# A two-layer vision tower: another order of every engine's work in a round, and another for its last round

## The diff under test

The same functions are called with the same arguments, in other orders on PE, ACT, POOL and DVE, in the loop and in the last round. In the last round the number of `warm` products goes from 36 to 30, and they stand elsewhere. SP, the experts and the arithmetic are untouched. The core of the diff:

```diff
 # PE, round_
                 q(*b0)
                 if C:
                     turn_x(2, *c0)
+                q(*b1)
+                if C:
                     turn_x(2, *c1)
                     qkv1(*c0)
                     qkv1(*c1)
-                q(*b1)
+                k(*b0)
                 if C:
                     turn_qk1(*c0)
-                k(*b0)
+                k(*b1)
                 if C:
                     s1(*c0)
                     turn_qk1(*c1)
-                k(*b1)
+                v(*b0)
...
-                s(*b1)
+                turn_x(0, *a1)
+                proj(*b0)
                 qk0(*a0)
-                if C:
-                    router(*c0)
-                turn_x(0, *a1)
-                if C:
-                    router(*c1)
-                s0(*a0)
                 qk0(*a1)
                 if C:
                     pe.wait_ge(S["rlg"], c0[1])
                 v0_(*a0)
-                turn_p(*b0)
+                s0(*a0)
+                turn_p(*b1)
                 s0(*a1)
                 if C:
                     pe.wait_ge(S["rlg"], c1[1])
                 v0_(*a1)
-                pv(*b0)
-                turn_p(*b1)
                 o0(*a0)
+                pv(*b1)
+                o0(*a1)
                 if C:
                     ranks(i - 1)
-                o0(*a1)
-                pv(*b1)
-                proj(*b0)
                 proj(*b1)
                 turn_x(1, *a0)
                 turn_x(1, *a1)
 # POOL, round_
+                root_q(*b0)
                 if C:
                     rotate(*c0)
                     rotate(*c1)
-                residual(i, *b0)
+                root_q(*b1)
                 if C:
                     centre(*c0)
+                    square(*c0)
                     centre(*c1)
...
-                root_q(*b0)
-                if C:
                     shift(*c1)
-                root_q(*b1)
+                residual(i, *b0)
+                residual(i, *b1)
 # DVE, round_, the end
+                retained(i + 1, *a0)
+                retained(i + 1, *a1)
                 if C:
                     next_base(i - 1, 0)
+                stats_of(i + 1, 1)
...
+                norm(i + 1, 1, 0)
+                projected(i, *b1)
+                norm(i + 1, 1, 1)
 # PE, last: the latent attention of c ahead of k of b, fewer warm products
                 q(*b0)
+                pe.wait_ge(S["xnT1"], b0[1])
+                qkv1(*c0)
+                pe.wait_ge(S["xnT1"], b1[1])
+                qkv1(*c1)
                 pe.wait_ge(S["h2"], c1[1] + 2)
                 q(*b1)
...
                 pe.wait_ge(S["sub"], b0[1])
-                warm('00')
-                pe.wait_ge(S["p1T"], c0[1])
-                pv1(*c0)
                 warm('00')
                 pe.wait_ge(S["p1T"], c1[1])
                 pv1(*c1)
-                warm('01')
-                pe.wait_ge(S["sub"], b1[1])
-                warm('10')
-                warm('11')
                 pe.wait_ge(S["om"], 3 * c0[1])
                 turn_om(*c0)
-                turn_p(*b0)
+                warm('00')
...
+                pe.wait_ge(S["sub"], b1[1])
+                turn_p(*b1)
```

More of the change, by code:

```diff
@@ L914, in round_ @@
                     turn_qk1(*c1)
-                k(*b1)
+                v(*b0)
                 if C:
                     s1(*c1)
-                    turn_p1(*c0)
-                v(*b0)
-                if C:
-                    turn_p1(*c1)
-                    pv1(*c0)
                 v(*b1)
                 if C:
-                    turn_om(*c0)
-                    pv1(*c1)
-                    out1(*c0)
+                    turn_p1(*c0)
+                    turn_p1(*c1)
                 turn_q(*b0)
                 if C:
+                    pv1(*c0)
+                turn_q(*b1)
+                turn_k(*b0)
+                if C:
+                    pv1(*c1)
+                turn_k(*b1)
+                if C:
+                    turn_om(*c0)
+                s(*b0)
+                if C:
                     turn_om(*c1)
+                    out1(*c0)
                     out1(*c1)
@@ L937, in round_ @@
                 tok(i + 1, 1)
-                turn_q(*b1)
-                turn_k(*b0)
+                turn_p(*b0)
                 if C:
                     turn_x(3, *c0)
-                turn_k(*b1)
-                s(*b0)
+                s(*b1)
                 if C:
                     turn_x(3, *c1)
-                turn_x(0, *a0)
-                s(*b1)
-                qk0(*a0)
+                pv(*b0)
                 if C:
                     router(*c0)
+                    router(*c1)
+                turn_x(0, *a0)
                 turn_x(0, *a1)
-                if C:
-                    router(*c1)
-                s0(*a0)
+                proj(*b0)
+                qk0(*a0)
                 qk0(*a1)
@@ L1013, in last @@
                 turn_qk1(*c0)
+                pe.wait_ge(S["cq"], b1[1])
+                k(*b1)
+                pe.wait_ge(S["q1T"], c0[1])
+                s1(*c0)
                 pe.wait_ge(S["ck"], b0[1])
                 v(*b0)
-                pe.wait_ge(S["q1T"], c0[1])
-                s1(*c0)
                 pe.wait_ge(S["ck"], b1[1])
@@ L1024, in last @@
                 turn_q(*b0)
+                pe.wait_ge(S["sub1"], c0[1])
+                turn_p1(*c0)
                 pe.wait_ge(S["v"], b1[1])
@@ L1030, in last @@
                 turn_k(*b0)
-                pe.wait_ge(S["sub1"], c0[1])
-                turn_p1(*c0)
+                pe.wait_ge(S["p1T"], c0[1])
+                pv1(*c0)
                 pe.wait_ge(S["qT"], b1[1])
@@ L1058, in last @@
                 turn_om(*c1)
+                turn_p(*b0)
+                pe.wait_ge(S["omT"], c1[1])
+                out1(*c1)
+                pe.wait_ge(S["sub"], b1[1])
+                turn_p(*b1)
                 pe.wait_ge(S["pT"], b0[1])
                 pv(*b0)
-                turn_p(*b1)
-                pe.wait_ge(S["omT"], c1[1])
-                out1(*c1)
                 pe.wait_ge(S["pT"], b1[1])
@@ L1094, in last @@
                 turn_qk1(*b0)
+                warm('01')
+                warm('11')
+                pe.wait_ge(S["q1T"], b0[1])
+                ranks(i - 1)
+                warm('11')
+                warm('10')
                 pe.wait_ge(S["rope"], b1[1])
@@ L1097, in last @@
                 turn_qk1(*b1)
[L1098 to L1102, removed]
                 pe.wait_ge(S["rank"], i)
@@ L1252, in round_ @@
                 if C:
-                    qk_t1(*c1)
-                    expo(pr1, "sub1", "ex1", *c0)
+                    qk_t1(*c0)
                 copy_heads(768, "ck", 0)
                 square(sqk, "psum_k", "sqk", *b1)
+                if C:
+                    qk_t1(*c1)
                 copy_heads(768, "ck", 1)
                 if C:
+                    expo(pr1, "sub1", "ex1", *c0)
+                values(*b0)
+                if C:
                     expo(pr1, "sub1", "ex1", *c1)
+                values(*b1)
+                if C:
                     p_t(pT1, 2, "psum_p1T", "p1T", *c0)
                     p_t(pT1, 2, "psum_p1T", "p1T", *c1)
-                values(*b0)
+                affine(qT, 0, "psum_qT", "qT", *b0)
+                gate_exp(i)
+                affine(qT, 0, "psum_qT", "qT", *b1)
+                affine(kT, 2, "psum_kT", "kT", *b0)
                 if C:
                     om_t(*c0)
-                values(*b1)
+                    om_t(*c1)
+                affine(kT, 2, "psum_kT", "kT", *b1)
+                expo(pr, "sub", "ex", *b0)
                 if C:
[L1267 to L1272, removed]
+                    router_row(i - 1, *c0)
+                p_t(pT, 0, "psum_pT", "pT", *b0)
                 if C:
                     x_t(3, *c0)
-                x_t(0, *a0)
-                if C:
                     x_t(3, *c1)
[L1278 to L1285, removed]
                 o_t(*b0)
                 if C:
+                    router_row(i - 1, *c1)
+                x_t(0, *a0)
+                expo(pr, "sub", "ex", *b1)
+                x_t(0, *a1)
+                qk_t0(*a0)
+                qk_t0(*a1)
+                p_t(pT, 0, "psum_pT", "pT", *b1)
+                if C:
                     router_exp(i - 1)
-                p_t(pT, 0, "psum_pT", "pT", *b1)
                 o_t(*b1)
@@ L1304, in last @@
                 c0, c1 = two(i - 1)
+                x_t(2, *c0)
+                x_t(2, *c1)
                 square(sqq, "psum_q", "sqq", *b0)
@@ L1323, in last @@
                 affine(kT, 2, "psum_kT", "kT", *b0)
+                expo(pr1, "sub1", "ex1", *c1)
                 affine(kT, 2, "psum_kT", "kT", *b1)
-                expo(pr1, "sub1", "ex1", *c1)
-                p_t(pT1, 2, "psum_p1T", "p1T", *c0)
+                p_t(pT1, 2, "psum_p1T", "p1T", *c1)
                 expo(pr, "sub", "ex", *b0)
```

(210 more changed lines are left out.)

42 lines of the change are left out of this document (12 added, 30 removed).

## The program it belongs to

```python
h = patches @ W + b                                      # 16x16 patches, 768 -> 192
h = h + retention(layernorm(h))                          # decay mask, no softmax
h = h + gated_12_head_attention(layernorm(h))            # 12 heads of 64, q and k normalised, gates from a top 2
h = h + latent_attention(layernorm(h))                   # 12 heads of 16, rotary, k = v, v normalised
h = h + mixture_of_experts(layernorm(h))                 # 16 experts, 2 for each token, 192 -> 768 -> 192
```

## Where the time went without the edit

| | |
|---|---|
| median of 3 runs | 714.9 us (712.1 to 716.52) |
| the profiled execution | 713.67 us, span 712.0 us, mean granted clock 0.959 |
| busy, share of the span | PE 629.9 us (88%), DVE 428.0 (60%), ACT 332.0 (47%), POOL 297.2 (42%) |
| 241 to 294 us, a stretch of the loop | PE busy 50.41 of 53 us, DVE 38.56, ACT 23.92, POOL 26.98, clock 1.00 |
| 400 to 500 us, the last round and the first gathers | PE busy 76.81 of 100 us, DVE 59.69, ACT 33.30, POOL 49.52, clock 0.86 |
| 500 to 712 us, experts and output | PE busy 184.24 of 212 us, clock 0.93 |

### Profiler output for the unedited kernel

How to read it: one execution, slowest core, us unless ns; L and a number is a source line. 1 busy time by engine, 2 the same in 40 slices (tenths; PEclk the granted TensorE clock), 3 DMA queues, 4 the chain that set the end, 5 groups by cost and what they waited for, 6 DMA issues and landing times.

```text
span 712.0 us, 19191 instructions
## 1 busy us (share of the span) xinstructions
PE 629.9 (88%) x6848; PEld 498.5 (70%) x6848; DVE 428.0 (60%) x1530; ACT 332.0 (47%) x653; POOL 297.2 (42%) x398
## 2 busy tenths in 40 slices
PE   7698999999999999999999897893599999999970
PEld 6557568578568568568568456672599999999970
DVE  3867588588588588588588495546244444444424
ACT  1054534435435345344345253222277777777740
POOL 2521641761762661671671562374133333333220
PEclk9999999999999999999999998997699999999995
DMA  8520010000000001001000389000355355421107
GB/s 308 150 76 19 2 23 16 17 17 17 17 4 30 17 0 34 17 0 34 17 0 0 88 234 319 10 11 27 100 179 173 115 178 177 141 81 42 36 23 203
DMA packets 28706, 52.53 MB, mean 74 GB/s; under 512 B 4427, under 2 KB 19631, under 8 KB 28290
## 3 DMA queue, kind: packets, MB, share of 16 engines
q1 hardware_dynamic: 21272, 40.00, 18.2%
q0 software_dynamic: 5408, 10.35, 4.6%
q10 hardware_dynamic: 1994, 1.76, 0.8%
HBM read 37.97 MB, written 14.13 MB: 73 GB/s over the span
## 4 chain that ended last, share of the span: by engine, by line
PE 66%; DVE 13%; issue 7%; POOL 6%; DMA 5%; SPq 1%; ACT 1%; POOLq 0%; DVEq 0%
PE slot L388 11%; PE slot L372 8%; PE slot L762 7%; PE slot L693 6%; PE slot L377 5%; PE slot L831 5%; PE slot L767 4%; PE slot L718 3%; PE slot L700 3%; PE slot L686 3%; PE slot L875 3%; POOL expert_rows L1466 3%; PE slot L823 2%; DMA b<-in_w_last 2%; PE slot L863 2%
## 5 line engine op out<-in xcount | busy, mean ns | idle before, releaser
L1388 POOL TENSOR_SCALAR mv<-mv 98x2 f32<-98x2 f32 x32 | 7.6, 236 | 204.3 <-DVE mv L1624 204.3
L465 POOL DMA_INDIRECT expert_parts<-ye,token x40 | 39.8, 996 | 121.1 <-DVE ye L553 114.1
L762 PE MATMUL slot<-ring,xnT 128*113 128x384 f32 x192 | 73.0, 502 | 3.5 <-DVE ring L1600 1.9
L533 DVE COPY pT<-ring 128x1152 f32 x40 | 32.3, 807 | 63.8 <-PE slot L377 60.5
L372 PE MATMUL slot<-xeT,pT 128*128 128x128 f32 x480 | 63.4, 283 | 0.0
L372 PEld LDWEIGHTS slot<-xeT,pT 128*128 128x128 f32 x480 | 58.9, 195 | 2.4
L1171 ACT ACTIVATE xnT<-slot 96x196 f32<-96x196 f32 (+1 forms) x64 | 19.1, 329 | 73.1 <-PE slot L686 37.0
L762 PEld LDWEIGHTS slot<-ring,xnT 128*113 128x113 f32 x192 | 31.0, 179 | 25.1 <-issue 5.7
L767 PE MATMUL slot<-ring,xnT 64*113 64x384 f32 x192 | 44.5, 538 | 0.0
L388 PE MATMUL slot<-pr 128*128 128x192 f32 x240 | 42.4, 327 | 0.0
L388 PE MATMUL slot<-qT,pr 128*128 128x192 f32 x240 | 42.3, 326 | 0.0
(11 more groups left out here) (210 smaller groups left out, 1545.5 us busy)
## 6 DMA issues: line engine op xcount, KB each, us to landing
ring<-in_w SPq DMA_DIRECT2D x16, 579.0 KB
ring<-in_w SPq DMA_DIRECT2D x16, 576.0 KB
expert_rows<-blank SPq DMA_DIRECT2D x16, 394.1 KB
x_in<-in_x SPq DMA_DIRECT2D x16, 294.0 KB, 2.9
xe<-expert_rows POOLq DMA_DIRECT2D x40, 97.0 KB, 3.2
ring<-expert_parts SPq DMA_DIRECT2D x8, 294.0 KB
ring<-in_w_moh SPq DMA_DIRECT2D x1, 1742.0 KB, 10.9
b<-in_b SPq DMA_DIRECT2D x1, 1536.0 KB, 6.2
```

Of the source, the lines that this page charges most:

```text
L465: pool.indirect_dma_start(out=parts, out_offset=bass.IndirectOffsetOnAxis(ap=token[:, b, 0:1], axis=0), in_=ye[:, b, :], in_offset=None).t ...
L533: dve.tensor_copy(w1[n].unsqueeze(1), ring[:, bass.ds(slot_of(e), 1), 0:W1C]).then_inc(s_w1, 1)
L762: pe.matmul(PS[hf][0:G, b * BANK:b * BANK + n], xnT[1][:, hf, 128 * b:128 * b + G], w_moh[:, c0:c0 + n], start=True, stop=False, skip_grou ...
```

## Forecast, written ahead of the run

PE was taken to bound the loop, dependences the last round. Net gain 1.4 - 0.7 - 0.3 = 0.4 us a round, 2.4 in six, plus 1.5 in the last round: 714.9 - 2.4 - 1.5 = 711.0 us, range 702 to 720.

## Measured

Slower: a run takes 4.3% more time than it did.

The changed kernel takes 746.4 us (median; 741.52 to 754.68) against 713.5 us (711.7 to 716.52) in the same comparison: a ratio of 1.0431, 95% interval 1.0394 to 1.0467. It is slower by 4.3%, and the time lies outside the predicted range.

A forecast was written before the change was run, and what follows sets the result against it.

The forecast's parts named there:

- its waits of 2.2 us a round: PE's waits in the loop, 11.6 us over 5.16 rounds; a perfect order was worth 13 us at most.
- The waits for the router's logits (1.0 us) and for omT (0.4 us): PE's waits in each loop round; both should go, since other PE work now lies between: 1.0 and 0.4 us.
- The bare end of the round: Behind o0(a1) PE keeps only the ranks and one projection; estimated wait 1 us a round, against 0.26 us before.
- The rotary sum and the value path: In the loop, POOL takes the root of q before c0's rotary sum; c's value path comes later: 0.3 us allowed.
- The last round gives 1.5 us: Last round, bound by dependences: the new order puts work of c in a 4.05 us hole, gaining 1.5 us, wide error.
- The strongest way to the other side: POOL's roots of q and the bare round end cost 1 us a round more, last round gives nothing: 718.5 us.

## Afterwards

### Why the prediction was wrong

The main cause of the 33 us: the new order makes v of tile c0, the values of the latent attention, come late, 24.6 us into a round of the loop instead of 20.1, so that PE waits 1.15 us for it, and TensorE's granted clock falls to half behind that wait in five of six rounds. Three measurements carry it. With that hole filled by products whose results nobody reads, and nothing else changed, the kernel took 724.3 instead of 746.4 us. With the roots of q on POOL made cheap (a multiplication of 0.21 us for a power of 2.29 us, which leaves q without its right norm) and two steps of the value path put earlier on DVE, all other new orders kept, it took 717.6 us in the median of ten runs, level with the kernel before (ratio 1.0026, 0.9988 to 1.0065, without the three slowest runs of 724 to 725 us); the cheap roots by themselves change nothing in the kernel before (ratio 0.9987). The roots cheap without the two steps left 735.3 us and a wait of 1.0 us for v, so POOL's and DVE's orders make the delay together; what DVE's two steps give without the cheap roots was not measured. The wait is not the whole condition of a fall: with the product with v one place later on PE the wait was 0.57 us, the kernel took 732.0 us, and the clock still fell in four rounds of six, in two of them behind other waits.

Point by point:

- *The loop is bound by PE, and its waits of 2.2 us a round are all that there is to gain.* Right for the kernel before: PE is busy for 51.69 of a round's 54.28 us, and 2.2 of the 2.6 us left are waits.
- *The waits for the router's logits (1.0 us) and for omT (0.4 us) go.* Right: neither is left in the trace.
- *The bare end of the round costs 1 us.* Right: 0.77 + 0.17 + 0.20 = 1.1 us in front of the next round's first product, where it was 0.26.
- *The rotary sum and the value path, pushed back by the root of q on POOL, cost 0.3 us a round.* This is the step that failed first. PE waits 0.7 us for the rotary sum and 1.15 us for v, 1.8 us a round in place of 0.3. The prediction saw the root of b0 ahead of the rotary sum, but not the chain behind it: the second root, then on DVE the norm of q of b1 that waits for it, then the sums of k, then the sum of squares that v needs.
- *No term for the clock.* It was left out altogether, and it was the largest: 31.5 us more in the loop, of which 6 x 2.08 = 12.5 are waiting at full clock, so 19 us go with the falls. In the profile of the kernel before the loop keeps the granted clock at 1.00 throughout, though PE waited 1.04 us at a time there too; nothing in the sum asked what more waits would do to the products behind it.
- *Not foreseen:* three waits in the middle of the round, for the weighed scores (0.8 us) and for normed rows (0.4 us twice), 1.6 us together where 0.5 us for normed rows had been, took back 1.1 of the 1.4 us that the two waits gone had given. The stretch ahead of the loop, 75.1 instead of 71.9 us, has no term in the prediction either; why it grew was not tried.
- *The last round gives 1.5 us, as its hole of 4.05 us is a wait for the scores of b1 which new work fills.* The size is near, 2.0 us to the first expert product, but by luck, as the reading of the hole was wrong. It lies inside `pv1` of c1 (the product with v), between the 43rd and the 44th of its 48 records, where no wait stands in the list (PE's timeline of the kernel before):

```profile
431.77 1.18 PE L875 MATMUL slot<-v_aug,pT 49*49 49x17 f32 x43
437.00 0.36 PE L875 MATMUL slot<-v_aug,pT 49*49 49x17 f32 x5 [4.05 <-issue]
```

  In the changed kernel a hole of 3.46 us lies inside the 48 records of another step, `pv` of b1:

```profile
474.15 0.91 PE L823 MATMUL slot<-pT,v_img 49*64 49x49 f32 x46 [0.18 <-issue]
478.52 0.26 PE L823 MATMUL slot<-pT,v_img 49*64 49x49 f32 x2 [3.46 <-issue]
```

  Both stand in a stretch where the experts' weights keep all DMA engines busy (share 1.03 before, 1.01 after). In each hole the DMA queue that the profile calls `instruction` moves one packet (between 433 and 435 us before, 475 and 477 us after). That PE lacks its next instructions there would fit, but it wasn't tried. It is not the wait for the scores of b1 that the new order was to fill.
- *The strongest way to the other side, 718.5 us,* was the right place (the roots of q on POOL) with the wrong size, since it too held the clock constant.

### What to carry to other kernels

When a tuned list is reordered, follow the longest chain of the engines that are not the bottleneck across all of them: here two roots of 2.3 us on a POOL that is half idle, and one step of DVE queued behind the second, moved an operand of PE by 4.4 us. Price a new wait of TensorE by what it does to the clock as well as by its own length: 1.15 us of waiting went with some 4 us more in a round whose clock fell, and a few products with unread results in the hole took 22 us off the kernel. When a round's busy time grows though its list of products is the same, look at the granted clock before anything else.

### What the runs showed of the hardware

- In the changed kernel the granted clock fell to 0.50 some 0.8 to 2.1 us after the end of a wait of 1.0 to 1.15 us, and stayed there for 6.8 or 10.2 us with PE busy throughout; with four unread products in the hole the wait was at most 0.17 us, and the clock stayed at 1.00 in five of six rounds. The rounds are not all alike: with equal lists and an equal wait (1.14 us) one round of six kept its clock. With the roots of q cheap, waits of 1.0 us for v were followed by a fall in three rounds of six. In the kernel before with cheap roots, a wait of 1.04 us for the router's logits was followed by a fall of 3.4 us in one round of six. The Trainium skill describes in "TensorE: Matmul & The Clock Gate", section "HAM oscillation — how this bites in real kernels", a kernel whose clock drops anew in each turn of a loop because PE waits once a turn; the trace agrees that the drop comes back, with five falls in six rounds, though the wait here is for POOL and not for a DMA, and shorter: 1.0 to 1.15 us, against about 3 to 5 us in the kernel described there.
- A wait of 2.7 to 2.9 us for the rotary sum, in the kernel before with one root of q moved, was followed by a fall of 3.4 us in four rounds and 6.8 us in one, no longer than the falls behind the 1.0 to 1.15 us waits for v (6.8 or 10.2 us). The length of the wait alone doesn't set how long the clock stays down.
- Inside a step of 24 small products with no wait among them PE stood still for 4.05 us before and 3.46 us after, while the DMA engines were fully busy (share 1.03 and 1.01).
